# Two-expert routing by sorted halves of 64 tokens in place of dense experts

## The edit

The tokens of a job are sorted by expert into 15 places ("halves") of 64 tokens, two places to a pair. An expert with more than 64 tokens gets several places. A running count on TensorE and some 20 small operations of VectorE give every token its two seats and every place its expert; the experts' numbers go to SyncE in two integers. A 0/1 matrix gathers the tokens by matmul (take), each place goes through its one expert (up, down), and the products are turned, weighted and returned by another 0/1 matrix (turn, give). All products are of split fp16 parts. At the start the weights are split on ScalarE and VectorE and written to DRAM; for each place SyncE then reads 512 KB, the four parts of one expert, into one of five buffers. `ORDER` and `TAKEN` are new strings.

```diff
-SPLITS = 8
-PARTED = 4
-ODD = E1 * 2
-LATE = 7
+FET = LANES + 2
 SPS = 2
 W = SPS * T
 JOBS = B // SPS
 CH = FF // 128
 UNITS = E1 * CH
+SPLITS = 2 * E1
+SHARE = 64
+HALVES = 15
+PAIRS = 8
+STAGES = 5
+SLOTS = 2 * SHARE * PAIRS
+CARRY = 4
...
+    def experts():
+
+        yield ("take", lane, 0)
+        for m in range(PAIRS + 2):
+            if m < PAIRS:
+                yield ("up", lane, m)
+            if m + 1 < PAIRS:
+                yield ("take", lane, m + 1)
+            if m > 1:
+                yield ("turn", lane, m - 2)
+            if 0 < m <= PAIRS:
+                yield ("down", lane, m - 1)
+            if m > 1:
+                yield ("give", lane, m - 2)
+
     if lane == PRE:
-        return [("split", lane, n) for n in range(SPLITS)] + [("part", lane, n) for n in range(PARTED)]
+        return [("split", lane, n) for n in range(SPLITS)]
+    if lane == FET:
+        return [("read", lane)] + [("fetch", lane, k) for k in range(HALVES)]
     if lane == MOE:
-        return ([("moe_start", lane)] + [(kind, lane, n) for n in range(PIECES) for kind in ("moe", "halve")]
-                + [("moe_end", lane), ("moe_out", lane), ("store", lane)])
+        return list(experts()) + [("moe_end", lane), ("moe_out", lane), ("store", lane)]
...
+        yh = per_lane(sb, "yh", [128, 2, SPS, D], F16)
+        chosen_ = per_lane(sb, "chosen", [128, SPS * E1], F16)
+        carried = per_lane(sb, "carried", [128, SPS, 2 * E1 + 1], F16)
...
+                elif kind == "split":
+                    e, a = st[2] % E1, 2 * (st[2] // E1)
+                    sp.wait_ge(s_w1lo, st[2] + 1)
+                    sp.sem_inc(s_passed, 1)
+                    sp.dma_start(kept[e * 128:(e + 1) * 128, a * FF:(a + 2) * FF],
+                                 halved(st[2]).rearrange("p h w -> p (h w)")).then_inc(s_kept[st[2] % 4], 16)
+                elif kind == "read":
+                    lane = g % LANES
+                    sp.wait_ge(s_span[lane], told_of(g // LANES, "code"))
+                    codes[g] = [sp.value_load(code[lane][0:1, n:n + 1], min_val=0, max_val=(1 << 24) - 1)
+                                for n in range(2)]
+                elif kind == "fetch":
+                    k = g * HALVES + st[2]
+                    if k == 0:
+                        sp.wait_ge(s_w1lo, SPLITS)
+                        for n in range(4):
+                            sp.wait_ge(s_kept[n], 16 * (SPLITS // 4))
+                    if k >= STAGES:
+                        before, part = divmod(k - STAGES, HALVES)
+                        sp.wait_ge(s_down, PAIRS * before + part // 2 + 1)
+                    sp.sem_inc(s_passed, 1)
+                    e = (codes[g][st[2] // 8] >> (3 * (st[2] % 8))) & 7
+                    sp.dma_start(stage[:, k % STAGES].rearrange("p n f -> p (n f)"),
+                                 kept[bass.ds(e * 128, 128), :]).then_inc(s_stage[k % STAGES], 16)
...
+                elif h == "D.cu":
+
+                    pe.wait_ge(s_span[s], told_of(g, "chosen"))
+                    one, n = chosen_[s], SPS * E1
+                    mm(o[:, 0:n], H("before"), one[:], start=True, stop=False, skip_group_check=True)
+                    mm(o[:, E1:n], H("ones"), one[:, 0:E1], start=False, stop=False, skip_group_check=True)
+                    mm(o[:, n:n + E1], H("ones"), one[:, 0:E1], start=False, stop=False, skip_group_check=True)
+                    last = mm(o[:, n:n + E1], H("ones"), one[:, E1:n], start=False, stop=True, skip_group_check=True)
+                elif h == "D.sl":
+                    pe.wait_ge(s_span[s], told_of(g, "seat"))
+                    pe.wait_ge(s_y16[s], turn(SORTED, g, "carried"))
+                    n = 2 * E1 + 1
+                    for m in range(PAIRS):
+                        for i in range(SPS):
+                            last = mm(o[:, m * n:(m + 1) * n], seat[:, i, m * 2 * SHARE:(m + 1) * 2 * SHARE],
+                                      carried[s][:, i, :], start=m == 0 and i == 0, stop=i == 1, skip_group_check=True)
...
-            def down(j, k):
-                e, c = divmod(k, CH)
-                o = take_bank(pe, j, *emptied(e)) if c == 0 else products(j, e)
-                if k % 2 == 0:
-                    pe.wait_ge(s_relu, j * UNITS + k + 2)
-                    for i in range(SPS):
-                        last = mm(o[:, i * D:(i + 1) * D], hT[:, k % HRING, i * T:(i + 1) * T], w2f[:, k, :],
-                                  start=c == 0 and i == 0, stop=False, skip_group_check=True)
-                    last.then_inc(s_down, 1)
-                    return
-                u = j * ODD + k // 2
-                hi, lo = hhi(u), hlo(u)
-                pe.wait_ge(s_hhi, hi_done(u))
+            def take(j, m):
+
+                s, n = j % LANES, j * PAIRS + m
+                o = take_bank(pe, j, ("take", MOE, m))
+                w = wide(m)
+                if m == 0:
+                    pe.wait_ge(s_span[s], told_of(j // LANES, "seat"))
+                    pe.wait_ge(s_y16[s], turn(SORTED, j // LANES, "ylo"))
+                for h in range(2):
+                    for i in range(SPS):
+                        last = mm(o[:, h * w:(h + 1) * w], yh[s][:, h, i, :],
+                                  seat[:, i, m * 2 * SHARE:m * 2 * SHARE + w],
+                                  start=h == 0 and i == 0, stop=i == 1, skip_group_check=True)
+                last.then_inc(s_take, 1)
+
+            def up(j, m):
+
+                s, n = j % LANES, j * PAIRS + m
+                o = take_bank(pe, j, ("up", MOE, m))
+                w = wide(m)
+                if m == 0:
+                    pe.wait_ge(s_span[s], told_of(j // LANES, "code"))
+                pe.wait_ge(s_drawn, n + 1)
+                seen = drawn[:, n % DRAWN]
+                for c in range(CH):
+                    for k in halves_of(m):
+                        a = (k % 2) * SHARE
+                        mm(o[:, c * w + a:c * w + a + SHARE], b1r[:, c * 128:(c + 1) * 128],
+                           mine[s][:, k:k + 1].to_broadcast((128, SHARE)),
+                           start=c == 0 and k % 2 == 0, stop=False, skip_group_check=True)
+                for k in halves_of(m):
+                    a, u = (k % 2) * SHARE, j * HALVES + k
+                    pe.wait_ge(s_stage[u % STAGES], 16 * (u // STAGES + 1))
+                    for c in range(CH):
+                        for part, h in ((0, 0), (0, 1), (1, 0)):
+                            last = mm(o[:, c * w + a:c * w + a + SHARE], stage[:, u % STAGES, part, c * 128:(c + 1) * 128],
+                                      seen[:, h, a:a + SHARE], start=False, stop=part == 1, skip_group_check=True)
+                last.then_inc(s_up, 1)
+
+            def down(j, m):
+
+                n, w = j * PAIRS + m, wide(m)
+                o = take_bank(pe, j, ("down", MOE, m))
+                pe.wait_ge(s_hhi, n + 1)
+                pe.wait_ge(s_hlo, n + 1)
+                held = inner[:, n % CAST]
+                for k in halves_of(m):
+                    a, u = (k % 2) * SHARE, j * HALVES + k
+                    for c in range(CH):
+                        for part, h in ((2, 0), (2, 1), (3, 0)):
+                            last = mm(o[:, a:a + SHARE], stage[:, u % STAGES, part, c * 128:(c + 1) * 128],
+                                      held[:, h, c, a:a + SHARE], start=c == 0 and part == 2 and h == 0 and a == 0,
+                                      stop=c == CH - 1 and part == 3, skip_group_check=True)
+                last.then_inc(s_down, 1)
+
+            def turn_back(j, m):
+
+                n = j * PAIRS + m
+                o = bank(j, ("down", MOE, m))
+                pe.wait_ge(s_made, n + 1)
+                pe.transpose(o[:, 128:256], made[:, n % TOLD, :], ident).then_inc(s_turn, 1)
+
+            def give(j, m):
+
+                s, n = j % LANES, j * PAIRS + m
+                if m == 0:
+                    o = take_bank(pe, j, ("give", MOE, 0))
+                    pe.wait_ge(s_read[s], read(j // LANES, "D.cT"))
+                    mm(o[:, 0:SPS * D], combT[s][:], b2f[:], start=True, stop=False, skip_group_check=True)
+                else:
+                    o = bank(j, ("give", MOE, 0))
+                pe.wait_ge(s_back, n + 1)
+                pe.wait_ge(s_ehi, n + 1)
+                pe.wait_ge(s_elo, n + 1)
                 for i in range(SPS):
-                    for w in (w2hi[:, k // 2, :], lo_of_unit(k)):
-                        mm(o[:, i * D:(i + 1) * D], hi[:, i * T:(i + 1) * T], w, start=False, stop=False,
-                           skip_group_check=True)
-                pe.wait_ge(*((s_hhi, hi_done(u) + 1) if j >= LATE else (s_hlo, u + 1)))
-                for i in range(SPS):
-                    last = mm(o[:, i * D:(i + 1) * D], lo[:, i * T:(i + 1) * T], w2hi[:, k // 2, :],
-                              start=False, stop=c == CH - 1, skip_group_check=True)
```

(146 more changed lines are left out.)

361 lines of the change are left out of this document (194 added, 167 removed).

## The computation

```python
y = x + layernorm(attn, ln1_g, ln1_b)
flat = y.reshape(-1, d)
logits = flat @ gate_W
topv, topi = jax.lax.top_k(logits, K)            # K = 2 of E = 8 experts
w = jax.nn.softmax(topv, axis=-1)
combine = jnp.sum(jax.nn.one_hot(topi, E) * w[..., None], axis=1)
h = jax.nn.relu(jnp.einsum('nd,edf->enf', flat, W1) + b1[:, None, :])   # d = 128, f = 512
eo = jnp.einsum('enf,efd->end', h, W2) + b2[:, None, :]
moe = jnp.einsum('ne,end->nd', combine, eo)
out = y + layernorm(moe.reshape(b, t, d), ln2_g, ln2_b)
```

## The kernel as it stood

| what | value |
|---|---|
| time, median of 2 | 484.31 us |
| profiled execution, span | 481.6 us |
| TensorE busy | 441.8 us (92%), 7733 matmuls |
| its weight loads | 367.4 us (76%) |
| VectorE busy | 346.6 us (72%) |
| ScalarE busy | 338.6 us (70%) |
| GpSimd busy | 264.0 us (55%) |
| moved by DMA | 11.45 MB |
| chain that ended last | TensorE 65%, VectorE 18%, GpSimd 10% |

### One profiled run, no edit

How to read it: one execution, slowest core, us unless ns; L and a number is a source line. 1 busy time by engine, 2 the same in 40 slices (tenths; PEclk the granted TensorE clock), 3 DMA queues, 4 the chain that set the end, 5 groups by cost and what they waited for, 6 DMA issues and landing times.

```text
span 481.6 us, 18875 instructions
## 1 busy us (share of the span) xinstructions
PE 441.8 (92%) x7733; PEld 367.4 (76%) x7733; DVE 346.6 (72%) x1041; ACT 338.6 (70%) x830; POOL 264.0 (55%) x512
## 2 busy tenths in 40 slices
PE   6957888888998999999999999999999999999893
PEld 4834566666666888887888788888798888889793
DVE  3489898888788777598975795778747748446563
ACT  2565778879777776967688768876886586565452
POOL 7892443142158674668545438656554765777302
PEclk9787999999999999999999999999999999999897
DMA  6940000000000000000000000000000000000000
GB/s 184 377 154 1 4 9 9 9 4 3 3 3 14 4 14 1 14 3 3 12 14 4 3 1 4 12 3 3 8 7 3 3 14 1 3 13 1 13 1 12
DMA packets 7948, 11.45 MB, mean 24 GB/s; under 512 B 600, under 2 KB 7224, under 8 KB 7480
## 3 DMA queue, kind: packets, MB, share of 16 engines
q1 hardware_dynamic: 7864, 10.24, 6.3%
HBM read 9.19 MB, written 1.05 MB: 21 GB/s over the span
## 4 chain that ended last, share of the span: by engine, by line
PE 65%; DVE 18%; POOL 10%; issue 4%; ACT 3%; DMA 0%; POOLq 0%; DVEq 0%
PE bk L681 9%; PE bk L670 7%; DVE m L1083 6%; PE bk L743 5%; PE bk L744 5%; PE bk L745 5%; PE bk L690 5%; PE bk L656 4%; PE bk L649 3%; PE bk L694 2%; PE bk L626 2%; ACT w1f L863 2%; PE bk L642 2%; PE bk L590 2%; PE bk L530 2%
## 5 line engine op out<-in xcount | busy, mean ns | idle before, releaser
L884 ACT ACTIVATE hT<-bk,pk 128x256 f32<-128x256 f32 x256 | 107.1, 483 | 35.3 <-PE bk L745 34.6
L1203 POOL TENSOR_TENSOR w2f<-hT,w2f 128x256 f16<-128x256 f32 x112 | 75.0, 673 | 74.0 <-DVE w2f L1098 74.0
L863 ACT ACTIVATE w1f<-bk 128x512 f32<-128x512 f32 (+1 forms) x192 | 98.9, 601 | 22.7 <-PE bk L656 22.1
L1083 DVE TENSOR_REDUCE m<-bk 128x4 f16<-128x512 f32 (+1 forms) x192 | 105.3, 617 | 8.0 <-PE bk L656 7.8
L681 PE MATMUL bk<-w2f,hT 128*128 128x128 f32 x512 | 79.1, 277 | 0.0
L1098 DVE CAST w2f<-hT 128x256 f16<-128x256 f32 x128 | 44.5, 350 | 43.1 <-ACT hT L884 42.8
L743 PE MATMUL bk<-yhi,w1hi 128*128 128x256 f16 x256 | 70.9, 277 | 0.0
L745 PE MATMUL bk<-yhi,w1lo 128*128 128x256 f16 x256 | 70.5, 275 | 0.0
L744 PE MATMUL bk<-ylo,w1hi 128*128 128x256 f16 x256 | 70.5, 275 | 0.0
L681 PEld LDWEIGHTS bk<-w2f,hT 128*128 128x128 f32 x512 | 67.2, 191 | 1.7 <-DVE m L1083 0.2
L670 PE MATMUL bk<-w1f,val 128*32 128x128 f32 (+1 forms) x1536 | 51.4, 275 | 1.2 <-ACT w1f L863 1.1
(11 more groups left out here) (162 smaller groups left out, 971.5 us busy)
## 6 DMA issues: line engine op xcount, KB each, us to landing
w1f<-in_w SPq DMA_DIRECT2D x1, 2048.0 KB, 14.9
w2f<-in_w SPq DMA_DIRECT2D x1, 2048.0 KB, 17.5
pk<-in_pack SPq DMA_DIRECT2D x1, 1690.0 KB, 8.4
xin<-in_x SPq DMA_DIRECT2D x8, 128.0 KB, 2.4
out<-outb SPq DMA_DIRECT2D x8, 128.0 KB, 2.1
ctxT<-in_turned SPq DMA_DIRECT2D x8, 77.0 KB
cin<-in_ctx SPq DMA_DIRECT2D x8, 77.0 KB
hf<-in_half SPq DMA_DIRECT2D x1, 416.0 KB, 10.5
```

The lines of the kernel that those rows point to most:

```text
L863: act.activation(probs[0:nk, ring(n, q), :], bank(g, st, q)[0:nk, :], ACT.Exp, scale=SCALE[L]).then_inc(s_exp, 1)
L884: act.activation(hT[:, k % HRING, :], bank(g, st)[:, m * W:(m + 1) * W], ACT.Relu, bias=P("b1")[:, k:k + 1]).then_inc(s_relu, 1)
L1083: dve.tensor_reduce(m8[s][:, i, NT * q:NT * (q + 1), 0], bank(g, st, q)[:, 0:NT * nk].rearrange("p (t k) -> p t k", t=NT), X_AXIS, ALU.max ...
L1203: pool.tensor_tensor(hlo(u), hT[:, k % HRING, :], hhi(u), ALU.subtract).then_inc(s_hlo, 1)
```

## Timing with the edit

The edit cost 21.1% of the run time.

The changed kernel takes 584.96 us (584.05 to 585.88) against 484.31 us: a ratio of 1.211, with a 95% interval of 1.207 to 1.215. It is slower by 100.7 us.

The account below looks back on a forecast made before the run. TensorE bounded the kernel before; weight fetches were expected to set the end. Experts start some 8 us after 147.8 us, 64 pairs of 5.2 us take 333 us, normalisation and store add 8: about 498 us, between 455 and 535.

Parts of the forecast that it names:

- a chain from down to the next fetch: Weight buffers: a pair's second half is requested only when down of the pair two before has ended; 5.2 us a pair.
- The fetch with its issue: Each 512 KB weight fetch: 2.4 us landing for 128 KB, about 1.0 us more for 512 KB, 0.3 us SyncE; 3.7 us.
- The sum over 64 pairs: Experts of all jobs: 5.2 us for each of 64 pairs, 333 us.
- its other terms: Before and after the pairs: first combine weights at 147.8 us, some 8 us to experts' start, 8 us for normalisation and store.
- the forecast 155.8 us: Start of the experts: some 8 us after the first combine weights (147.8 us).
- The size of a round: One pair of places: 3.7 us of fetch with issue, then half an up, take and turn, and down; 5.2 us.
- the TensorE terms of the sum: TensorE's part of each pair: half an up 0.4 us, take and turn 0.3 us, down 0.8 us.
- The 64-column matmul itself: TensorE in the experts: 35 ns each with its own weight load, about 420 per job, 14.7 us.
- TensorE's saved 24 us: TensorE's own work: falls by some 3 us a job, 24 us in all.
- The other side: Other lanes' steps hide the fetches and TensorE's saving counts in full: about 460 us; chance of faster by over 2%: 0.27.
- dismissed VectorE: VectorE: loses 11 us a job, gains some 16 to 18 us of splitting, sorting and seating; stays below TensorE.

## Looking back

### Why the prediction was right on the direction and wrong on the size

**The main cause.** Dense expert work that kept TensorE full was exchanged for chains of short steps that TensorE, in one fixed order, waits for. It idles for 129.3 us instead of 39.8, 89.5 of the 100.7 us; its waits ahead of the experts' matmuls went from 2.7 to 60.1 us, and those ahead of all other matmuls from 27.8 to 57.2 us. Two kinds of waits of the experts carry this. One is the fetch of weights, requested too late: without the fetches after the first five the kernel took 537.5 instead of 585.0 us (47.4 us), and with each fetch split in two, so that its first half starts earlier, 548.8 us (36 us) at the same bytes. Of the 46.5 us of span that the missing fetches gave back, 20.4 are busy time of the same matmuls, at a granted clock of 0.906 instead of 0.880. The other is the way of each pair of places through ScalarE and VectorE: without fetches, leaving out two thirds of the matmuls of up and down moved the time by 4.9 us only (532.7 us), while leaving out VectorE's two low parts of each pair as well, and the give matmuls of one of them, moved it by 26.3 us more (506.4 us), 5.1 of them ahead of the first take, where nothing was changed.

**Slower, by a chain from down to the next fetch: right.** The prediction said that five buffers force the second half of a pair to be requested only after down of the pair two before, and put the round at 5.2 us. In the last job the chain that ended last runs exactly so. The fetch with its issue was forecast at 3.7 us; from down's end to the use of the weights, that chain shows 3.6 to 4.4 us, 3.2 to 4.0 of them the transfer.

**The sum over 64 pairs: the step that failed.** The time was forecast as 64 equal rounds of 5.2 us, 333 us, between the start of the experts and the end (with its other terms it comes to 497 us, not 498). From the first take (159.6 us) to the last give (573.7 us) it was 414 us, 81 us more, and this is nearly all that the forecast lacks. The largest part is the hand-over between jobs, which the sum counted like any other round: seven of them took 95 us instead of 36, 13.6 us each. In the last of them the gives wait for ScalarE and VectorE, the next take waits 4.5 us for its seats, and up and down start anew; in the others the lanes' steps stand between as well, and TensorE was idle for 27 of the 95 us. Without later fetches the hand-overs took 95.6 us, so the fetches are not their cause. The first pair and the last give took 14 us instead of 5, and the 56 rounds inside the jobs 305 instead of 291. The experts also started 3.8 us later than the forecast 155.8 us.

**The size of a round: near on average, and partly by luck.** Inside the jobs a pair took 5.5 us. But the TensorE terms of the sum, half an up, a take, a turn and a down, were put at 0.4, 0.3 and 0.8 us, 1.5 in all; in the last job they measured 0.82, 0.64 and 1.29 us, 2.75 in all. The 64-column matmul itself was priced at 35 ns and takes 29 to 31 ns at full clock; in these rounds the granted clock was 0.50, and one takes 55 ns. Such rounds took 6.0 to 7.2 us, but the last two of that job, which wait for no fetch, only 2.5 and 1.6 us, and the mean of its seven was 5.1 us. In the first two jobs TensorE was idle for only some 3 us of 39 and of 46 us: there the lanes' work, more than the fetch, fills the round.

**TensorE's saved 24 us: not there.** Its busy time rose by 11.2 us, at a mean granted clock of 0.88 instead of 0.97. Without the fetches after the first five it was 9.2 us below that of before.

**The other side, 460 us if the fetches are hidden: wrong too.** With no fetches after the first five the time was 537.5 us. The prediction took it that TensorE, once its weights are there, runs back to back as the dense experts did, and dismissed VectorE because its busy time stays below TensorE's. Busy time was not the question: each pair goes from TensorE through ScalarE, ScalarE and VectorE, ScalarE, and ScalarE and VectorE again, and each of these hops is a place where everything behind it in TensorE's order stands. In the last job of the run without later fetches, 1.7 us pass between turn and give of a pair, of which TensorE had 0.72 us nothing to do.

**What is not settled.** The kernel without fetches, with a third of the matmuls of up and down and no low parts, still took 506.4 us, 24 us more than the kernel before on the same chip. Some 7 us of this lie ahead of the experts: its first take starts at 157.2 us, where the dense experts' first matmul of W1 started at 149.9 us. Its hand-overs still took 89 us. Putting the gives a pair later took 12.0 us off the run without fetches. An attempt to shorten the hand-over between jobs by putting the next take earlier made that kernel slower by 28.7 us, 8.7 of them longer waits for the seats; leaving the seats of later jobs unbuilt moved nothing that can be measured (hand-overs of 94 instead of 96 us). How the rest divides between the hand-over, the lanes' own waits and ScalarE's hops stays open.

### What to carry to other kernels

Fewer operations on the full engine are worth something only if the new form keeps that engine full: count the hops to other engines per unit of work, not only the matmuls. Where a dense block that hardly waits lies under other work's latency, taking it away lays those waits bare: here TensorE's waits ahead of the untouched work doubled, from 27.8 to 57.2 us. When one round is multiplied by its number, price the change from one group of rounds to the next by itself: here seven such hand-overs cost 95 us. For a ring of buffers, work out between which two steps a slot becomes free and is needed again, and free its parts apart if they are read at different times: here the same bytes in two transfers were worth 36 us.

### What the runs showed of the hardware

A 128x128 fp16 load and a matmul of 64 columns followed each other every 29 to 31 ns at full clock, and one of 128 columns every 55 ns (in the kernel before, from 464.30 to 464.52 us); a load took 95 ns or more in the trace, so it ran beside the matmuls ahead of it. The Trainium skill, page "TensorE: Matmul & The Clock Gate", section "Back-to-back issue gap", gives an issue floor of about 25 ns for up to 64 columns, which the trace comes near; its sustained 81 ns for pairs of load and matmul at 128 columns is not what this trace shows, and the measurement decides.

After waits for a fetch of 0.9 to 3.5 us, the last job's matmuls of 64 columns ran at the lower clock level (granted clock 0.50 from 545.7 to 548.5 us and from 559.3 to 562.1 us) and took 55 ns each. In the last job without later fetches the granted clock was 0.50 in its first pairs (500 to 506 us) and 1.00 after (508 to 514 us).

A fetch of 32 partitions, 128 KB, landed after 2.1 us at the least (median 2.3) and one of all 128 partitions, 512 KB, after 3.2 us at the least (median 4.4), so 384 KB more cost about 1.1 us at the least. An estimate from these two is that some 1.7 us don't depend on the bytes. The Trainium skill, page "DMA: Bandwidth & Descriptors", section "Anatomy of one DMA — SWDGE (gpsimd) path", puts the fixed part at about 2.0 us for transfers that GpSimd issues; these were issued by SyncE, and the estimate comes near it.

The waits that a trace names can misstate what their removal is worth: here 30.2 us were seen on the fetch and 47.4 us came back without it, some 20 us of them busy time at a higher granted clock, while 37.5 us of TensorE's busy time taken off the kernel without fetches gave back 4.9 us.
